# A cross-attention loop with both value halves back to back, the whole out-product behind the next scores, and the projections split over the step

**Trace summary.** The page is one execution under the profiler, slowest core; times in us unless marked ns, Lnnn a source line. Parts: engine busy times, 40 slices in busy tenths (PEclk is TensorE's granted clock), DMA queues, the critical chain, the costliest instruction groups (busy, mean ns, idle before and its releaser), DMA issues.

```text
span 1765.1 us, 35101 instructions
## 1 busy us (share of the span) xinstructions
PE 1696.6 (96%) x12005; PEld 1532.1 (87%) x12005; DVE 1271.7 (72%) x3002; ACT 791.1 (45%) x1636; POOL 645.0 (37%) x504
## 2 busy tenths in 40 slices
PE   6999999999999997899999999999999999999998
PEld 6898988988988877799999999999999987888887
DVE  4577777767777676677676777777677678877776
ACT  4444444444444443344444444444444454444443
POOL 0111111111111107554445554444455516656655
PEclk8999999999999998999999999999999999999999
DMA  5000100100100041111111111111111141121100
GB/s 173 3 28 28 43 27 27 39 27 27 42 27 31 26 161 31 43 48 40 49 44 40 48 48 37 43 46 39 45 48 48 33 132 34 37 69 40 36 13 24
DMA packets 102445, 80.37 MB, mean 46 GB/s; under 512 B 9696, under 2 KB 100964, under 8 KB 101860
## 3 DMA queue, kind: packets, MB, share of 16 engines
q1 hardware_dynamic: 102372, 79.42, 15.5%
HBM read 41.64 MB, written 16.78 MB: 33 GB/s over the span
## 4 chain that ended last, share of the span: by engine, by line
PE 85%; DVE 8%; issue 2%; ACT 2%; DMA 1%; POOL 1%; SPq 1%; DVEq 0%; POOLq 0%; ACTq 0%
PE b_proj L516 29%; PE b_out L516 22%; PE b_score L516 17%; PE b_pv L516 11%; PE b_pv L756 3%; PE b_misc L516 2%; ACT prob L1078 1%; PE b_misc L595 1%; DVE keys L1532 1%; DMA xin<-in_x_dram 1%; DVE qT L1718 1%; ACT k_sq L1044 1%; DVE k_sq L1694 0%; DVE weights L1658 0%; DVE summed L1458 0%
## 5 line engine op out<-in xcount | busy, mean ns | idle before, releaser
L516 PE MATMUL b_proj<-hT,weights 128*128 128x256 f32 x3456 | 435.3, 286 | 11.6 <-DVE keys L1532 11.5
L516 PEld LDWEIGHTS b_proj<-hT,weights 128*128 128x128 f32 x3456 | 422.8, 193 | 14.4 <-issue 14.1
L516 PE MATMUL b_out<-weights,U 128*128 128x512 f32 (+1 forms) x2048 | 396.3, 347 | 3.3 <-DVE summed L1459 3.3
L516 PEld LDWEIGHTS b_out<-weights,U 128*128 128x128 f32 x2048 | 314.8, 190 | 75.9 <-issue 16.3
L1781 POOL TENSOR_TENSOR prob<-prob,sm 128x512 f32<-128x512 f32 x128 | 143.2, 1139 | 560.2 <-DVE sm L1429 373.2
L516 PE MATMUL b_score<-keys,qT 128*128 128x64 f32 (+1 forms) x2048 | 237.7, 275 | 0.0
L516 PEld LDWEIGHTS b_score<-keys,qT 128*128 128x128 f32 x2048 | 234.2, 192 | 0.1
L1310 DVE TENSOR_TENSOR U<-b_pv,U 128x512 fp32r<-128x512 f32 x256 | 164.5, 684 | 93.5 <-ACT U L970 93.0
L970 ACT ACTIVATE U<-b_pv 128x512 fp32r<-128x512 f32 x256 | 139.9, 596 | 146.0 <-PE b_pv L516 145.1
L970 ACT ACTIVATE qT<-b_proj,norm_w 128x256 f32<-128x256 f32 x256 | 107.0, 470 | 134.6 <-PE b_proj L516 134.6
L516 PE MATMUL b_pv<-PT,V 64*128 64x256 f32 (+1 forms) x1152 | 154.7, 339 | 7.3 <-DVE U L1310 4.6
(11 more groups left out here) (168 smaller groups left out, 2365.6 us busy)
## 6 DMA issues: line engine op xcount, KB each, us to landing
mask_rot<-qT SPq DMA_DIRECT2D x256, 64.0 KB, 2.0
xin<-in_x_dram SPq DMA_DIRECT2D x16, 256.0 KB, 2.8
res<-in_x_dram SPq DMA_DIRECT2D x16, 256.0 KB, 2.9
x_scratch<-summed SPq DMA_DIRECT2D x32, 128.0 KB, 1.9
y_scratch<-ln_out SPq DMA_DIRECT2D x32, 128.0 KB, 2.0
xin<-y_scratch SPq DMA_DIRECT2D x16, 256.0 KB, 2.7
res<-y_scratch SPq DMA_DIRECT2D x16, 256.0 KB, 2.8
mask_rot<-keys SPq DMA_DIRECT2D x64, 64.0 KB, 2.0
```

What stands on the lines that cost most here:

```text
L516: return nc.tensor.matmul(dst, lhsT, rhs, start=start, stop=stop, skip_group_check=True)
```

**Starting point.**

| | before |
|---|---|
| time, median of 3 | 1767.64 us |
| the profiled execution | 1766.91 us |
| its span | 1765.1 us |
| PE busy | 1696.6 us (96%) |
| DVE busy | 1271.7 us (72%) |
| ACT busy | 791.1 us (45%) |
| POOL busy | 645.0 us (37%) |
| PE busy, 110 to 560 us (cross loop) | 99% |
| granted TensorE clock there | 1.00 |

**Computes.**

```python
# 64 batches x 64 tokens x 256; context 64 x 64 x 128; float32 throughout
h = layernorm(x)
q = h @ Wq                               # 16 heads of 128
k, v = ctx @ Wk, ctx @ Wv                # 8 heads, each used by two query heads
attn = softmax(q k^T / sqrt(128), masked by key)
x = x + (attn @ v) @ Wo                  # cross attention: the stage of the change
# then on layernorm(x): self attention with rope and RMS norms, and a
# mixture of 8 experts with the top 2 of each token
```

**Patch.** For the cross stage TensorE, ScalarE and VectorE each get a `cross_step` and a `cross_attention` of their own. A step is now: transpose of the probabilities, two pairs of projections, both value halves (the second in the projection banks), transposes for the next group's rows (odd steps), scores of the next tile, both halves of the out-product, two more pairs of projections. On VectorE the tail of a tile moves from the step of the next tile to the end of its own. Each engine's call of `attention(CROSS)` becomes `cross_attention()`; GpSimd's code and the queue's stay as they are.

```diff
@@ -285,6 +285,15 @@
             return (((slice(0, P), ln_w[:, 0, 0:1]),),
                     ((slice(0, P), twice_w[:]), (slice(P, D), ln_w[:, 0, 1:2])))
 
+        def value_bank(ph, half, b, t, n):
+
+            return b_pv[b] if half == 0 or ph == SELF else b_proj[b]
+
+        def ready_and_next(it, t):
+
+            ready = it * 2 + t // GT + 1
+            return ready, ready + t % 2
+
         def is_first(c):
             return type(c) is int and c == 0
 
@@ -750,15 +759,16 @@
             def transpose_probs(ph, n, t):
                 s = att[ph]
                 pe.wait_ge(s["probs"], 2 * n + 2)
-                need(pe, s["u_hi"], 4 * n)
-                need(pe, s["u_lo"], 4 * n)
+                used = 4 * n if ph == SELF else 4 * n - 2 if type(n) is not int or n > 0 else 0
+                need(pe, s["u_hi"], used)
+                need(pe, s["u_lo"], used)
                 for j in range(NPAIR):
                     last = nc.tensor.transpose(b_pv[j // 4][:, j % 4 * P:(j % 4 + 1) * P],
                                                prob[:, j].rearrange("p b c -> p (b c)"), eye_f[:])
                     if j % 4 == 3:
                         last.then_inc(s["pT_ps"], 1)
 
-            def prob_v(ph, n, t, half):
+            def prob_v(ph, n, t, half, ready=None):
                 s = att[ph]
                 if half == 0:
                     pe.wait_ge(s["pT_hi"], 2 * n + 2)
@@ -769,12 +779,14 @@
                         pe.wait_ge(s["v_lo"], n + 1)
                         wait_read(pe, n_group(n, t), KPAIR + NPAIR + t % GT)
                 for b in range(2):
-                    if half == 1:
+                    if half == 1 and ph == SELF:
                         pe.wait_ge(s["u_hi"], 4 * n + b + 1)
                         pe.wait_ge(s["u_lo"], 4 * n + b + 1)
+                    elif half == 1 and is_there(ready, GROUPS):
+                        pe.wait_ge(s["proj_ev"], PROJ[ph] * ready + (7 if t % 2 else 3) + b)
                     rows = slice(b * S, (b + 1) * S)
                     if ph == CROSS:
-                        last = mm3(b_pv[b][:], lambda l: V[rows, t, l, 0:DV],
+                        last = mm3(value_bank(ph, half, b, t, n)[:], lambda l: V[rows, t, l, 0:DV],
                                    lambda l: PT[rows, l, half * 512:(half + 1) * 512], first=True, final=True)
                     else:
                         for a in range(2):
@@ -864,6 +876,53 @@
                 if ph == SELF and t % 2 and is_there(ahead, GROUPS):
                     square_sums(ahead)
 
+            def cross_step(it, t):
+                ph, n = CROSS, it * STEPS + t
+                group_of[t] = it * 2 + t // GT
+                ready, next_ = ready_and_next(it, t)
+                transpose_probs(ph, n, t)
+                if t % 2 == 0 and is_there(ready, GROUPS):
+                    slot = (t // GT + 1) % 2
+                    uses_of[slot] = (it + (t // GT + 1) // 2) * 16 + 16
+                    transpose_ctx(ready, slot)
+                if is_there(ready, GROUPS):
+                    for j in ((6, 7) if t % 2 else (2, 3)):
+                        project_pair(ph, ready, j)
+                prob_v(ph, n, t, 0)
+                prob_v(ph, n, t, 1, ready)
+                if t % 2 and is_there(next_, GROUPS):
+                    transpose_rows(ph, next_)
+                if is_there(n + 1, TILES):
+                    scores(ph, n + 1, it * 2 + (t + 1) // GT, (t + 1) % STEPS)
+                project_out(ph, n, 0)
+                project_out(ph, n, 1)
+                if is_there(next_, GROUPS):
+                    if t % 2:
+                        pe.wait_ge(att[ph]["hT_hi"], next_ + 1)
+                        pe.wait_ge(att[ph]["hT_lo"], next_ + 1)
+                    for j in ((0, 1) if t % 2 else (4, 5)):
+                        project_pair(ph, next_, j)
+
+            def cross_attention():
+                ph = CROSS
+                transpose_rows(ph, 0)
+                transpose_ctx(0, 0)
+                first_work(ph, 0)
+                second_work(ph, 0)
+                transpose_rows(ph, 1)
+                scores(ph, 0, 0, 0)
+                pe.wait_ge(att[ph]["hT_hi"], 2)
+                pe.wait_ge(att[ph]["hT_lo"], 2)
+                for j in range(2):
+                    project_pair(ph, 1, j)
+                for t in range(STEPS):
+                    cross_step(0, t)
+                with pe.Fori(1, PASSES - 1) as it:
+                    for t in range(STEPS):
+                        cross_step(it, t)
+                for t in range(STEPS):
+                    cross_step(PASSES - 1, t)
+
             def attention(ph):
                 transpose_rows(ph, 0)
                 if ph == CROSS:
@@ -1083,12 +1142,12 @@
                     act.wait_ge(s["pT_ps"], 2 * n + i + 1)
                     copy(PT[:, 0, i * 512:(i + 1) * 512], b_pv[i][:]).then_inc(s["pT_hi"], 1)
 
-            def u_high(ph, n, half):
+            def u_high(ph, n, half, t=None):
                 s = att[ph]
                 for b in range(2):
                     act.wait_ge(s["pv_ps"], 4 * n + 2 * half + b + 1)
                     copy(U[:, half, 0, :, b * S:(b + 1) * S],
-                         b_pv[b][:].rearrange("p (h c) -> p h c", h=NPAIR)).then_inc(s["u_hi"], 1)
+                         value_bank(ph, half, b, t, n)[:].rearrange("p (h c) -> p h c", h=NPAIR)).then_inc(s["u_hi"], 1)
 
             def split_experts():
                 for name, dst, src in (("wg", W_g, q_flat[0][:, 0:2048]), ("wu", W_u, q_flat[0][:, 2048:4096])):
@@ -1199,6 +1258,48 @@
                 seed_scores(ph, n + 2)
                 u_high(ph, n, 1)
 
+            def cross_step(it, t):
+                ph, n = CROSS, it * STEPS + t
+                ready, next_ = ready_and_next(it, t)
+                probs_high(ph, n)
+                if t % 2 == 0 and is_there(ready, GROUPS):
+                    ctx_copy(ready, (t // GT + 1) % 2)
+                if is_there(ready, GROUPS):
+                    for j in ((6, 7) if t % 2 else (2, 3)):
+                        read_pair(ph, ready, (t // GT + 1) % 2, j)
+                u_high(ph, n, 0, t)
+                u_high(ph, n, 1, t)
+                if t % 2 and is_there(next_, GROUPS):
+                    rows_high(ph, next_)
+                if is_there(n + 1, TILES):
+                    for b in range(2):
+                        exps(ph, n + 1, (t + 1) % STEPS, b)
+                seed_scores(ph, n + 2)
+                if is_there(next_, GROUPS):
+                    for j in ((0, 1) if t % 2 else (4, 5)):
+                        read_pair(ph, next_, (t // GT + 1 + t % 2) % 2, j)
+
+            def cross_attention():
+                ph = CROSS
+                rows_high(ph, 0)
+                act.wait_ge(consts_in, N_CONSTS)
+                stage_first_mask()
+                ctx_copy(0, 0)
+                work(ph, 0, 0, False)
+                work(ph, 0, 0, True)
+                rows_high(ph, 1)
+                for b in range(2):
+                    exps(ph, 0, 0, b)
+                    read_pair(ph, 1, 1, b)
+                seed_scores(ph, 1)
+                for t in range(STEPS):
+                    cross_step(0, t)
+                with act.Fori(1, PASSES - 1) as it:
+                    for t in range(STEPS):
+                        cross_step(it, t)
+                for t in range(STEPS):
+                    cross_step(PASSES - 1, t)
+
             def attention(ph):
                 rows_high(ph, 0)
                 if ph == CROSS:
@@ -1438,12 +1539,12 @@
                     low(PT[:, 1, i * 512:(i + 1) * 512], b_pv[i][:], PT[:, 0, i * 512:(i + 1) * 512]
                         ).then_inc(s["pT_lo"], 1)
 
-            def u_low(ph, n, half):
+            def u_low(ph, n, half, t=None):
                 s = att[ph]
                 for b in range(2):
                     dve.wait_ge(s["u_hi"], 4 * n + 2 * half + b + 1)
                     c = slice(b * S, (b + 1) * S)
-                    low(U[:, half, 1, :, c], b_pv[b][:].rearrange("p (h c) -> p h c", h=NPAIR),
+                    low(U[:, half, 1, :, c], value_bank(ph, half, b, t, n)[:].rearrange("p (h c) -> p h c", h=NPAIR),
                         U[:, half, 0, :, c]).then_inc(s["u_lo"], 1)
 
             def tail_sum(ph, n, t, it):
@@ -1606,6 +1707,38 @@
                 if ch and ph == CROSS:
                     tail_norm(ch, *before_)
 
+            def cross_step(it, t):
+                ph, n = CROSS, it * STEPS + t
+                ready, next_ = ready_and_next(it, t)
+                probs_low(ph, n)
+                u_low(ph, n, 0, t)
+                u_low(ph, n, 1, t)
+                if t % 2 and is_there(next_, GROUPS):
+                    rows_low(ph, next_)
+                if is_there(n + 1, TILES):
+                    softmax_shift(ph, n + 1, (t + 1) % STEPS)
+                    softmax_sum(ph, n + 1, (t + 1) % STEPS)
```

(23 more changed lines are left out.)

**Outcome.** Change in run time: +0.59%.

| | before | after |
|---|---|---|
| time, median of 5 | 1767.64 us (1766.38 to 1769.42) | 1778.95 us (1775.46 to 1780.42) |
| ratio, with its 95% interval | | 1.0059 (1.0044 to 1.0073) |
| span of the profiled execution | 1765.1 us | 1777.0 us (its time 1778.95) |
| PE / DVE busy | 1696.6 / 1271.7 us | 1685.7 / 1269.7 us |

The kernel is 0.6% slower. VectorE is as busy as before, and PE is even busy for less time: what was added is waiting, and at the end of the stage a slower TensorE on top of it.

The account below looks back on a forecast made before the run. The prediction took TensorE as the limit through the cross loop, with everything else having to fit behind it. It summed 1767.6 - 13 + 23 + 9 = 1787 us and gave 1786 us, 1772 to 1797 with 8 in 10.

Parts of the forecast that it names:

- VectorE's chain in the even step: Cross loop: low halves finish 5.3 us into the odd step, stalling TensorE 1.5 to 1.7 us fourteen times, about 23 us.
- The gain in the steady loop: Cross loop: waits on U (0.56 us, even steps) and b_out (0.3, odd) go, saving about 13 us over 30 steps.
- The edges: Last two tiles: uncovered chain 4.7 us each, last U 2, less 2 lost before, 9 net; start about zero.
- The way to the other side: Cross stage: VectorE's chain overlaps better, odd stall vanishes, edges cost half, giving 1759 us; chance of faster 0.08.

**Why the prediction was right in direction and mostly in mechanism, and too slow by 7 us.**

**The main cause.** The change put VectorE's tail (residual sum and layer norm, 4.2 us) at the end of its own step, so in VectorE's order it stands ahead of the low half of the next tile's transposed probabilities, which TensorE needs 3.8 us into the next step. With the tail alone put behind those low halves, up to tile 28, the kernel took 1755.8 us: 23 us less than the change (1778.95), and 0.7% faster than the kernel before (1767.64). Without that order the change would be a gain. By place, 10.6 of the 11.9 us of longer span stand in the last two tiles, where nothing covers the wait and TensorE's clock falls behind it; in the loop the stall only eats what the change gains.

**VectorE's chain in the even step** (row norm, tail sum, tail norm and low halves end 5.3 us into the odd step, a stall of 1.5 to 1.7 us fourteen times, about 23 us). Right in mechanism, 4 us too high. The low halves ended 5.1 us into the odd step. The stall came in the fourteen odd steps named and took 1.10 to 1.56 us, 18.9 us in all. It went entirely when VectorE's order was changed. That 5.1 is so near to 5.3 is in part luck: the softmax sums ended 3.5 us behind the scores, not 4.1, and the even step was 17.9 us long, not 18.3, and the two errors cancel.

**The gain in the steady loop** (13 us, from the waits on U and on the output bank). This is the step that failed, by its size and by what it left out. Two steps took 37.40 us before and 35.88 with the stall removed: 1.52 us, or 23 us over 15 pairs. The waits that the prediction counted are less than it took them for. In the kernel before they are 0.40 us in an even step on average, where its one row showed 0.56, and 0.20 in an odd one: 9 us, not 13. What it left out is that a run of value products (64 rows of the array, where everything around them uses 128) has a price of its own, and that the change makes one run out of two. With the two halves pulled apart again by transposes, and no wait with it, two steps took 36.52 instead of 35.88 us at a full granted clock: up to 0.32 us per run. The Trainium skill, TensorEngine Tiling (Array Packing), Key Properties, says that a change of the tiling mode drains TensorE; the pieces of TensorE's work right behind the added run, 0.15 to 0.19 us longer here, agree with that. About 0.3 us of the 1.52 is in neither and stays open. So gain and stall cancelled in the loop (37.40 against 37.29 us for two steps), where the prediction had left 10 us of loss.

**The edges** (two waits of 4.7 us and a last wait of 2 us on U at the end, less 2 that the old order lost, 9 us net; nothing at the start). The sum came out near: +10.6 us from tile 30 to the end, +1.1 in the two tiles before, -0.4 at the start. Its make-up did not, so that is luck in part. The two waits were there, 5.0 and 5.1 us from the end of the transposes to the first value product, but the last U cost 0.8 and not 2, and the clock was missing from the sum. TensorE stood still and then ran at a granted clock of 0.65 over 14 us, a mix of its two levels (1.2 and 2.4 GHz): the scores of the last tile took 7.02 us against 3.53 before. With 30 products whose results nobody reads put into each of the two waits, the clock stayed at 1.00, the scores took 3.71 us, and the kernel took 1772.6 us, 6.4 less in spite of more work. The Trainium skill, TensorE: Matmul & The Clock Gate, What's actually happening, says that the clock follows how busy the array has recently been and stands at 1.2 GHz when idle; the run with the added products agrees. Moving the tail for these two tiles alone won 7.5 us. Of the 7.9 us that its profile shows there, 2.4 are less waiting (7.5 us in place of 9.9), and the rest is faster work on TensorE.

**The way to the other side** (VectorE's chain overlaps better, 1759 us) did not happen: the chain ran in the order of its rows before and ended 0.2 us sooner than added up, which left the stall in every one of the fourteen steps.

**The sum.** Forecast from 1767.6 us: -13 + 23 in the loop and +9 at the edges, about 1787 us, given as 1786. Measured in the spans: -1.4 us in the loop, +11.3 at the edges (the first two tiles and the last four), and +2.0 in the stages behind, which the change doesn't touch: in the six kernels made from the change, which share this code, they took 1116.9 to 1120.5 us, so this can't be told from scatter. The forecast was too slow because it had the loop at +10; the edges and the rest made up for 4 us of it.

**What to carry to other kernels.**

When work moves on an engine that is off the critical path, write down that engine's order with its deadlines: which of its results does the bottleneck want next, and what now stands ahead of it. Here 4.2 us of work that nobody waits for stood ahead of 1.3 us that TensorE did wait for, and swapping the two turned a loss of 0.6% into a gain of 0.7%. Look at the last iterations separately, where the work that covered a latency has run out, and price a wait of TensorE there by the clock behind it as well as by its own length.

**What the runs showed of the hardware.**

- A run of value products on 64 rows has a price of its own, apart from any wait: up to 0.32 us per run here, where two halves of six products each were issued with 128-row transposes between them. The transposes or scores right behind the added run took 0.15 to 0.19 us longer, and the second run 0.90 us instead of 0.81.
- The clock behind a wait. In the changed kernel waits of 1.10 to 1.56 us in every second step of the loop left the granted clock at 1.00. With the value halves pulled apart by transposes they were 1.40 to 1.89 us, and the clock fell in 3 of 14 such steps, to 0.50 for the next scores (7.02 us instead of 3.72). It fell behind waits of 1.53, 1.76 and 1.79 us and held behind others of 1.79 and 1.89 in the same execution, so the length of the wait alone doesn't decide it; what does was not tried. In the profiled execution the span grew by 28.7 us, about 16 of them by these falls.
- Products whose results nobody reads, 3.6 us of them in each of two waits, were worth 6.4 us net through the clock alone: the value products behind the first wait began as late as without them, 5.54 us from the start of the transposes.
